# The causal mask of a state-space scan: from two extra products into the free rows of the log-decay product

## What was changed

The two mask products go, and with them the identity and the triangle in bf16. `rows` and `parts` have 128 partitions, of which the sums and head selectors take few. The mask is now put into other partitions of the same product, which the copies never touch. The tile's 128 columns are taken in two halves of 64: a bank now holds all eight heads of one half instead of four heads of all columns. For each half there is a left side of its own (`parts` gets one more dimension). On the right, for each head, partition 16 holds -2^100 over the first half, and partitions 64 and on a triangle of -2^100; on the left, ones let each token of the same half pick its row of the triangle, which is all that the two left sides differ in, and let the tokens of the second half pick partition 16.

With this the copies into `parts` write both left sides, the fill of `rows` and `parts` becomes a copy of a pattern that GpSimd makes, later in VectorE's start; the layout of `m` follows the halves, so that both score products wait for both exponentials; GpSimd's weighting becomes one instruction for all heads; and `ysq` shares its buffer with `y2`, with a wait for it.

```diff
-    parts = keep("parts", [P, 2, GT], F32R)
+    parts = keep("parts", [P, 2, 2, GT], F32R)
-    m = m_flat[:, 0:NH * P].rearrange("p (h l) -> p h l", h=NH)
+    m = m_flat[:, 0:NH * P].rearrange("p (b h l) -> p b h l", b=2, h=NH)
-    ysq = keep("ysq", [P, NB, P])
+    ysq = y2
...
     def dve_row_constants(dve, u):
-        dve.wait_ge(const_step.sem, CONST_HEADS)
-        heads = sel_a[:].rearrange("p (h o) -> p h o", o=1).to_broadcast([P, NH, GT])
-        DVE.tensor_scalar(rows[u][:], heads, -1.0, None, ALU.mult).then_inc(cleared.sem, 1)
+        dve.wait_ge(const_step.sem, CONST_PATTERNS)
+        DVE.tensor_copy(rows[u][:].rearrange("p h (i l) -> p h i l", i=TG),
+                        row_pattern.rearrange("p (h o l) -> p h o l", h=NH, o=1).to_broadcast([P, NH, TG, P])
+                        ).then_inc(cleared.sem, 1)
...
-        for hf in range(2):
+        for b in range(2):
 
             if due(t - 1):
-                pe.wait_ge(m_ready.sem, m_ready.of(t - 1, hf + 1))
-            PE.matmul(banks[2 + hf][:], parts[:, par, c], rows[par][:, hf::2, c], start=True,
-                      stop=False)
-            PE.matmul(banks[2 + hf][:], ident16[:], later[:].rearrange("p (o l) -> p o l", o=1
-                                                                       ).to_broadcast([P, HH, P]),
-                      start=False, stop=True).then_inc(dd_done.sem, 1)
+                pe.wait_ge(m_ready.sem, m_ready.of(t - 1, b + 1))
+            at = i * P + b * HC
+            PE.matmul(banks[2 + b][:], parts[:, par, b, c], rows[par][:, :, at:at + HC], start=True,
+                      stop=True).then_inc(dd_done.sem, 1)
...
-        for hf in range(2):
-
-            pl.wait_ge(m_ready.sem, m_ready.of(t, hf + 1))
-            apart(pl, t)
-            PL.tensor_tensor(xw[:].rearrange("p (h d) -> p h d", d=HD)[:, hf::2, :],
-                             xtok[:].rearrange("p (h d) -> p h d", d=HD)[:, hf::2, :],
-                             m[:, hf * HH:(hf + 1) * HH, P - 1:P].to_broadcast([P, HH, HD]),
-                             ALU.mult).then_inc(xw_ready.sem, 1)
+        pl.wait_ge(m_ready.sem, m_ready.of(t))
+        PL.tensor_tensor(xw[:].rearrange("p (h d) -> p h d", d=HD), xtok[:].rearrange("p (h d) -> p h d", d=HD),
+                         m[:, 1, :, HC - 1:HC].to_broadcast([P, NH, HD]), ALU.mult).then_inc(xw_ready.sem, 1)
...
-            dve.wait_ge(m_ready.sem, m_ready.of(t, hf + 1))
-            DVE.tensor_tensor(mg[:, heads, :], banks[4 + hf][:].rearrange("p (h l) -> p h l", l=P),
-                              m[:, heads, :], ALU.mult).then_inc(mg_ready.sem, 1)
+            dve.wait_ge(m_ready.sem, m_ready.of(t))
+            DVE.tensor_tensor(mg[:, heads, :].rearrange("p h (b l) -> p h b l", b=2),
+                              banks[4 + hf][:].rearrange("p (h b l) -> p h b l", h=HH, b=2),
+                              m[:, :, hf::2, :].rearrange("p b h l -> p h b l"), ALU.mult).then_inc(mg_ready.sem, 1)
...
-                sp.dma_start(parts[32 * k:32 * k + NH, u, col(i)].bitcast(F32), part
+                sp.dma_start(parts[32 * k:32 * k + NH, u, :, col(i)].bitcast(F32),
+                             part.rearrange("h (o l) -> h o l", o=1).to_broadcast([NH, 2, P])
                              ).then_inc(rows_ready[u][i], 16)
```

More of the change, by code:

```diff
@@ L39 @@
 MASKED = -1e30
+FAR = -2.0 ** 100
+HC = P // 2
 ROW = D + 5
@@ L182, in attention @@
     rank = keep("rank", [P, NE])
-    ident16 = keep("ident16", [P, P], BF16)
-    later = keep("later", [P, P], BF16)
     sel_a = keep("sel_a", [P, NH], F32R)
@@ L254, in attention @@
     zt = [sb("zt0", [P, NB, GT]), zt1]
+    row_pattern = ct1[:].rearrange("p j l -> p (j l)")[:, 0:NH * P]
+    part_pattern = ct1[:].rearrange("p j l -> p (j l)")[:, NH * P:(NH + 2) * P]
     h = sb("h", [P, TG, D])
@@ L334, in attention @@
     og_ready = sig("og_ready")
-    xw_ready = sig("xw_ready", 2)
+    xw_ready = sig("xw_ready")
     dec_ready = sig("state_decayed")
@@ L505, in pool_selectors @@
         pl.wait_ge(const_step.sem, done)
[L506 to L514, removed]
+        by_head = row_pattern.rearrange("p (h l) -> p h l", h=NH)
+        by_half = row_pattern.rearrange("p (h b l) -> p h b l", h=NH, b=2)
+        ends = part_pattern.rearrange("p (v l) -> p v l", v=2)
+        for buf in (row_pattern, part_pattern, sel_e[:].bitcast(F32)):
             PL.memset(buf, 0.0).then_inc(const_step.sem, 1)
@@ L519, in pool_selectors @@
             pl.wait_ge(const_step.sem, done)
-            PL.affine_select(out=parts[:], in_=parts[:], compare_op=ALU.not_equal, fill=1.0, base=-32 * k - NH,
-                             pattern=[[0, 2], [0, GT]], channel_multiplier=1).then_inc(const_step.sem, 1)
+            PL.affine_select(out=by_head, in_=by_head, compare_op=ALU.not_equal, fill=-1.0, base=-32 * k,
+                             pattern=[[-1, NH], [0, P]], channel_multiplier=1).then_inc(const_step.sem, 1)
+            PL.affine_select(out=ends, in_=ends, compare_op=ALU.not_equal, fill=1.0, base=-32 * k - NH,
+                             pattern=[[0, 2], [0, P]], channel_multiplier=1).then_inc(const_step.sem, 1)
+            done += 2
+        pl.wait_ge(const_step.sem, done)
+        PL.affine_select(out=by_half[:, :, 0, :], in_=by_half[:, :, 0, :], compare_op=ALU.not_equal, fill=FAR,
+                         base=-CROSS, pattern=[[0, NH], [0, HC]], channel_multiplier=1).then_inc(const_step.sem, 1)
+        PL.affine_select(out=ends[:, :, HC:P], in_=ends[:, :, HC:P], compare_op=ALU.not_equal, fill=1.0, base=-CROSS,
+                         pattern=[[0, 2], [0, HC]], channel_multiplier=1).then_inc(const_step.sem, 1)
+        pl.wait_ge(const_step.sem, done + 2)
+        PL.affine_select(out=by_half, in_=by_half, compare_op=ALU.is_ge, fill=FAR, base=HC,
+                         pattern=[[0, NH], [0, 2], [1, HC]], channel_multiplier=-1).then_inc(const_step.sem, 1)
+        for v in range(2):
+            half = ends[:, v, v * HC:(v + 1) * HC]
+            PL.affine_select(out=half, in_=half, compare_op=ALU.not_equal, fill=1.0, base=-HC,
+                             pattern=[[-1, HC]], channel_multiplier=1).then_inc(const_step.sem, 1)
+        done += 5
+        assert done == CONST_PATTERNS
+        for k in range(PARTS):
+            pl.wait_ge(const_step.sem, done)
             for n in range(NB):
@@ L526, in pool_selectors, with dve_part_constants @@
                                  pattern=[[-1, P // HD], [0, HD]], channel_multiplier=1).then_inc(const_step.sem, 1)
-            done += 1 + NB
+            done += NB
         assert done == CONSTS
     CONST_HSUM = CONST_IDENT + 2 + NB * 4
-    CONSTS = CONST_HSUM + 6 + PARTS * (1 + NB)
-    CLEARED = 3
+    CROSS = 16
+    CONST_PATTERNS = CONST_HSUM + 3 + 2 * PARTS + 5
+    CONSTS = CONST_PATTERNS + PARTS * NB
+    CLEARED_ONES, CLEARED = 1, 5
     ALL_CONSTS = CONSTS + 1
     def dve_row_constants(dve, u):
-        dve.wait_ge(const_step.sem, CONST_HEADS)
-        heads = sel_a[:].rearrange("p (h o) -> p h o", o=1).to_broadcast([P, NH, GT])
-        DVE.tensor_scalar(rows[u][:], heads, -1.0, None, ALU.mult).then_inc(cleared.sem, 1)
+        dve.wait_ge(const_step.sem, CONST_PATTERNS)
+        DVE.tensor_copy(rows[u][:].rearrange("p h (i l) -> p h i l", i=TG),
+                        row_pattern.rearrange("p (h o l) -> p h o l", h=NH, o=1).to_broadcast([P, NH, TG, P])
+                        ).then_inc(cleared.sem, 1)
+    def dve_part_constants(dve):
+        dve.wait_ge(const_step.sem, CONST_PATTERNS)
+        for u in range(2):
+            DVE.tensor_copy(parts[:, u].rearrange("p v (i l) -> p v i l", i=TG),
+                            part_pattern.rearrange("p (v o l) -> p v o l", v=2, o=1).to_broadcast([P, 2, TG, P])
+                            ).then_inc(cleared.sem, 1)
     def dve_clear(dve):
@@ L732, in act_front @@
             act.wait_ge(fr_done.sem, fdone(f, key))
+            if f == 1:
+                act.wait_ge(cleared.sem, CLEARED + 1)
             if key == "c0" and due(f - 2):
@@ L915, in pe_turns @@
         for n in range(NB):
-            PE.matmul(banks[6][:, col(n)], sel_e[:, n, :], parts[:, par, c], start=True, stop=True,
+            PE.matmul(banks[6][:, col(n)], sel_e[:, n, :], parts[:, par, 0, c], start=True, stop=True,
                       skip_group_check=True)
-        last = parts[:, par, i * P + P - 1:i * P + P]
+        last = parts[:, par, 0, i * P + P - 1:i * P + P]
         PE.matmul(banks[6][:, DI:DI + NH], last.to_broadcast([P, P]), sel_a[:], start=True, stop=True,
@@ L968, in act_decays @@
     def act_decays(act, t, tp):
-        for hf in range(2):
-            act.wait_ge(dd_done.sem, dd_done.of(t, hf + 1))
-            if hf == 0 and due(t - 1):
+        for b in range(2):
+            act.wait_ge(dd_done.sem, dd_done.of(t, b + 1))
+            if b == 0 and due(t - 1):
                 act.wait_ge(mg_ready.sem, mg_ready.of(t - 1))
```

(14 more changed lines are left out.)

## What the kernel has to compute

```python
lcs = jnp.cumsum(dt_c * A, axis=1)               # per head, falling along the chunk
lcsT = jnp.transpose(lcs, (0, 2, 1))
diff = lcsT[:, :, :, None] - lcsT[:, :, None, :]
M = jnp.exp(jnp.where(mask, diff, -jnp.inf))     # mask: lower triangle
G = jnp.einsum('blhn,bihn->bhli', C_c, B_c)
intra = jnp.einsum('bhli,bihp->blhp', M * G, x_c)
inter = jnp.einsum('blh,blhn,bhpn->blhp', jnp.exp(lcs), C_c, h)
h_new = total_decay[:, :, None, None] * h + jnp.einsum('bhl,blhp,blhn->bhpn', M[:, :, -1, :], x_c, B_c)
```

## The kernel as it stood

| what | value |
|---|---|
| median of the timed runs | 905.09 us |
| profiled execution | 902.56 us |
| its span | 900.8 us |
| TensorE busy, whole span | 805.3 us (89%) |
| VectorE busy, whole span | 741.1 us (82%) |
| TensorE busy from 300 to 340 us | 37.48 us |
| VectorE busy from 300 to 340 us | 35.98 us |
| ScalarE busy from 300 to 340 us | 31.62 us |
| GpSimd busy from 300 to 340 us | 23.50 us |
| granted TensorE clock from 300 to 340 us | 1.00 |

### Its profile

How to read it: one execution, slowest core, us unless ns; L and a number is a source line. 1 busy time by engine, 2 the same in 40 slices (tenths; PEclk the granted TensorE clock), 3 DMA queues, 4 the chain that set the end, 5 groups by cost and what they waited for, 6 DMA issues and landing times.

```text
span 900.8 us, 25195 instructions
## 1 busy us (share of the span) xinstructions
PE 805.3 (89%) x8010; PEld 680.5 (76%) x8010; DVE 741.1 (82%) x2280; ACT 666.0 (74%) x1623; POOL 535.9 (59%) x1034
## 2 busy tenths in 40 slices
PE   4699999999999999999999999997869799999990
PEld 3488787777777777777777777776658699999990
DVE  7477887988989898998989899888867778888881
ACT  5678888787878778787868778785458577877871
POOL 5244363464657556555655655463665877777785
PEclk9899999999999999999999999999979999999995
DMA  7200000010102022030203000000245476666640
GB/s 196 37 2 4 4 4 16 1 34 9 45 10 59 14 63 65 27 92 9 28 16 89 14 8 12 9 10 11 57 124 141 120 195 181 182 177 189 185 111 1
DMA packets 60301, 57.46 MB, mean 64 GB/s; under 512 B 17864, under 2 KB 43998, under 8 KB 60172
## 3 DMA queue, kind: packets, MB, share of 16 engines
q1 hardware_dynamic: 55211, 47.27, 20.6%
q0 software_dynamic: 4960, 8.58, 2.8%
HBM read 44.14 MB, written 19.99 MB: 71 GB/s over the span
## 4 chain that ended last, share of the span: by engine, by line
PE 32%; DVE 25%; issue 18%; POOL 14%; ACT 3%; DMA 3%; SPq 3%; POOLq 1%; DVEq 0%; ACTq 0%
POOL out_dram L2272 6%; PE bank L891 6%; DVE xt L801 5%; DVE mg L1063 4%; POOL moe_y L2267 4%; PE bank L689 3%; PE bank L691 3%; PE bank L690 3%; PE bank L963 3%; PE bank L875 2%; DMA rows<-csplit 2%; PE bank L877 2%; DVE ob L1116 2%; SPq L1749 2%; DVE state L1090 2%
## 5 line engine op out<-in xcount | busy, mean ns | idle before, releaser
L1054 POOL TENSOR_TENSOR y<-y,zt 128x256 f32<-128x256 f32 x64 | 46.9, 733 | 170.3 <-DVE y L1078 85.4
L975 ACT ACTIVATE m<-bank 128x512 f32<-128x512 f32 x128 | 69.2, 592 | 72.0 <-PE bank L877 71.8
L689 PE MATMUL bank<-thi,whi 128*128 128x512 f32 x224 | 104.6, 467 | 13.5 <-DVE cs L825 9.6
L2179 PE MATMUL bank<-moe_w,moe_hid 128*128 x728 | 107.2, 277 | 0.0
L2272 POOL DMA_INDIRECT out_dram<-moe_y,moe_token x91 | 91.2, 1002 | 19.7 <-issue 10.8
L2142 PE MATMUL bank<-moe_h_turned,moe_w_now 128*128 128x128 f32 x728 | 99.8, 282 | 1.5 <-DMA moe_w_now<-pair_weights 1.5
L2179 PEld LDWEIGHTS bank<-moe_w,moe_hid 128*128 128x128 f32 x728 | 96.5, 193 | 0.1
L1063 DVE TENSOR_TENSOR mg<-bank,m 128x512 f32<-128x512 f32 x128 | 82.3, 684 | 16.2 <-PE bank L891 15.5
L2142 PEld LDWEIGHTS bank<-moe_h_turned,moe_w_now 128*128 128x128 f32 x728 | 91.8, 198 | 2.0 <-ACT moe_h_turned L2095 1.9
L691 PE MATMUL bank<-thi,wlo 128*128 128x512 f32 x224 | 88.8, 396 | 0.0
L690 PE MATMUL bank<-tlo,whi 128*128 128x512 f32 x224 | 88.7, 396 | 0.0
(11 more groups left out here) (259 smaller groups left out, 2353.9 us busy)
## 6 DMA issues: line engine op xcount, KB each, us to landing
moe_w_now<-pair_weights SPq DMA_DIRECT2D x91, 259.0 KB, 3.2
moe_block_in<-pair_rows SPq DMA_DIRECT2D x91, 66.5 KB, 2.4
pair_weights<-in_L_ffn_W_dram SPq DMA_DIRECT2D x31, 128.0 KB
parts<-csplit SPq DMA_DIRECT2D x128, 4.0 KB
rows<-csplit SPq DMA_DIRECT2D x128, 4.0 KB
pair_rows<-spare_row SPq DMA_DIRECT2D x29, 66.5 KB, 3.6
out_dram<-moe_y,moe_token POOLq DMA_INDIRECT x91, 3.3
pair_rows<-xall,row_index POOLq DMA_INDIRECT x64, 2.6
```

What stands on the lines that cost most here:

```text
L689: PE.matmul(bank[:], whi[:, w], thi[:], start=True, stop=False)
L2179: mm = PE.matmul(o, hid[:, u % HID, k, n, :], w2[:, bass.ds(e, 1), n, :].rearrange("p o d -> p (o d)"), start=False, stop=n == FB - 1, ski ...
```

## Timing with the edit

New time over old: 0.9936, so faster.

The kernel after takes 898.79 us (median of 9 runs, 892.69 to 901.08), the kernel before 904.87 us in the same comparison: ratio 0.9936, 95% interval 0.9919 to 0.9953. That is 6.1 us, where 15 were forecast. The profiled execution spans 896.1 us against 900.8.

What follows compares the result with a forecast made beforehand. The prediction took the scan as bound by TensorE, the busiest engine, and VectorE close behind, taking turns on the chain of waits. Mask products, copies and start summed as 905 - 16 + 2 - 1 = 890 us, range 878 to 900.

Steps and rivals of the forecast that it cites:

- 16 us of TensorE's mask products on the path: Scan, TensorE: of 29 us of mask products removed, four of eight per group lie on the chain, 16 us gained.
- off the path: Scan, GpSimd: two state weightings become one, claimed to lie off the path, with no time counted in the sum.
- will only wait longer: Scan, tiles where VectorE leads: TensorE's freed time only becomes longer waiting for the landing rows; no cost counted.
- the doubled copies into the left sides: Scan, copies into the parts: twice as large, 0.1 to 0.2 us more per group, 2 to 3 us lost.
- VectorE's regrouped reads: Scan, VectorE's score products: regrouped reads of the decays, charged nothing in the sum, named only as a risk.
- The decay product at strided rows: Scan, TensorE: the decays' own product stays at 512 columns, and its strided rows were expected to cost nothing.
- The microsecond forecast as gained at the start: Start: the 2.34 us rows fill leaves the chain's head, wider fills come while TensorE waits; about 1 us gained.
- The strongest way to slower: Scan, VectorE: 128 score products each 0.2 us longer, 26 us, ending near 915 us; chance of slower 0.10.
- the rivals: Whole kernel, outcomes other than faster (0.82): within 0.3%, chance 0.08; slower, chance 0.10, strongest through longer score products.

## Review

### Why the prediction was wrong

The forecast was 15 us faster, from 16 us of TensorE's mask products on the path; 6.1 us came, and from another part of the change.

**The main cause of the measured 6 us is GpSimd's merged weighting.** The change makes the weighting of the tokens for the state one instruction instead of two. That alone, in the kernel before, took 897.5 us, ratio 0.9941 (0.9924 to 0.9957), as much as the whole change with 0.9936. With the whole change except that, and with TensorE's removed work put back (each decay product made twice), the kernel took 906.0 us, ratio 1.0040 (1.0023 to 1.0058); with the merged weighting as well it took 899.8 us, ratio 0.9940. The prediction named the two weightings that become one and called them "off the path". They are what TensorE waits for ahead of the first tile's state product, but merging them took that wait only from 7.3 to 5.9 us in ten groups, 0.14 us of the 0.40 us that a group gained. More of it shows on VectorE: three groups of its instructions, which run beside GpSimd's later products, got shorter by 0.45 us per group of tiles when the weightings merged. That a VectorE instruction runs longer beside a GpSimd product is what the rows show: a 128x32 comparison took 191 ns with none beside it, 662 ns on average beside one in the kernel before and 507 ns with the weightings merged, and in all of these 22 cases it ended 45 to 52 ns behind that product. How: the Trainium skill, "Perfetto Trace Analysis", section "Optimizing Scalar/DVE Operations", says that GpSimd and VectorE share a read port of the on-chip memory; these lengths agree with it, but no run here separates it from other causes.

**The failed step is the 16 us for the mask products.** It counted four of a group's eight products, 0.92 us, as gained in each of 16 groups. Left out alone, the mask products brought nothing: 907.0 us, ratio 1.0020 (0.9991 to 1.0050). In the whole change, putting TensorE's work back cost 1.0 us (899.8 against 898.8), within the spread of both. The forecast's size came only in the first four groups, where TensorE of the kernel before was busy for 39.5 to 39.8 of each 40 us between 40 and 160 us: they took 142.4 us against 146.3 with the work put back. By the start of the eleventh group the trace without that work was 5.1 us ahead of the one with it, at the end 1.7 us. Two things stood against the sum:

- A piece on the chain is worth its length only until the next engine's chain is as long. In the first tile of a group GpSimd's routing steps and weighting were 0.7 us behind TensorE before, so TensorE's saving there went into that wait: 1.4 us on average in the whole change, 1.7 us with the products alone left out. In the other tiles VectorE leads: with two of its steps lightened, the group of the kernel after fell from 39.05 to 38.52 us. So the steady group gained 0.5 us from the removal (39.70 to 39.2 us, in groups at full clock), half of the 0.92 us forecast.
- The longer wait lowers the clock. With the products alone left out, directly behind waits of 1.7 to 1.8 us the granted clock went from 2.4 to 1.2 GHz, and the groups with such a fall took 40.7 to 41.1 us in place of 39.2. With these waits filled with work that nobody needs, the same kernel went from 907.0 to 898.0 us (ratios to the kernel before 1.0020 and 0.9941). The prediction counted idle time of TensorE as free ("will only wait longer"); with the products alone left out it cost as much as the removal brought. The Trainium skill, "TensorE: Matmul & The Clock Gate", section "Part 1: The HAM clock gate (the "warmup" mystery)", says that a gate passes half of the clock's pulses or all of them by how busy the array has been; the trace of the kernel after agrees, with 0.60 granted in the 4 us behind such a wait and 1.00 in the 4 us with it. In the whole change, where the merged weighting shortens the wait, the fall came in three of the ten groups from 200 to 600 us, and between 600 and 680 us the half clock lasted some 13.6 us longer than in the kernel before (granted 0.87 and 0.79 in two stretches of 40 us, 0.96 and 0.87 before). What these falls cost the whole change was not measured by itself.

**The other steps.** That TensorE "will only wait longer for the landing rows" was wrong in the object: from 200 to 600 us that wait shrank, from 2.2 us in eight groups to one of 0.8 us, so the doubled copies into the left sides, forecast at 2 to 3 us, did not show on the path. That the sum charged nothing for VectorE's regrouped reads held: its score product took 685 ns before and 684 ns after. The decay product at strided rows got no dearer (532 ns before, 439 ns after in the same stretch). The microsecond forecast as gained at the start was not seen: the first score product came at 41.2 us before and at 43.2 us in the profile of the kernel after, where VectorE's first scaling of the weights took 2.38 us beside GpSimd's fill; in five other kernels with the change's start it took 1.02 us and the first score product came at 40.5 to 43.5 us. That is the spread of single executions, and no gain. Together the parts other than removal and merged weighting cost 0.4% (the ratio 1.0040 above, where both weightings waited for both exponentials); which of them does was not tried.

The strongest way to slower, longer score products, did not happen. The one that did, the clock, was not among the rivals.

### What to carry to other kernels

Work removed from the busiest engine is worth what the next chain allows: look at each place where that engine already waits, and add what is removed ahead of it. On TensorE a wait that grows is not neutral, since the half clock can follow it and then more than was saved is paid (here 0.5 us saved in a group, and 1.5 us or more paid in a group with a fall); the granted clock in short stretches behind the longest wait shows it. And a small part of a change on an engine that seems idle half the time should be timed alone: here it brought, by itself, as much as the whole change.

### What was not expected of the hardware

- From 200 to 600 us, where TensorE was otherwise busy, waits of 1.45 to 1.83 us in the kernel after and in the one with the mask products left out were followed by 3.4 us at half the granted clock; waits of up to 0.9 us in the same place, in ten groups of the kernel before, were not followed by any. But in the kernel after a group waited 1.64 us without a fall, and with the mask products alone left out two groups waited 1.66 us without one, so the length of the wait alone does not decide it.
- A kernel with 64 x 0.46 us less TensorE work took the same time, and adding 12 groups x 1.4 us of useless work made it 7 us faster by the ratios to the kernel before (907.0 to 898.0 us by the medians).
- One GpSimd product of 128x256 took 642 ns, two of 128x128 832 ns, and merging them shortened VectorE instructions that run beside GpSimd's later products by up to 155 ns each.
- A VectorE comparison of 128x32 beside a GpSimd product ended 45 to 52 ns behind that product in all 22 cases looked at, whether it had started 0.11 us or 0.77 us behind the product's start.
